# Moving a bias addition to VectorE, and reordering the small work of an attention stage

**Trace summary.** The page is one execution under the profiler, slowest core; times in us unless marked ns, Lnnn a source line. Parts: engine busy times, 40 slices in busy tenths (PEclk is TensorE's granted clock), DMA queues, the critical chain, the costliest instruction groups (busy, mean ns, idle before and its releaser), DMA issues. The chain is left out here.

```text
span 1845.0 us, 31424 instructions
## 1 busy us (share of the span) xinstructions
PE 1569.1 (85%) x11349; PEld 1457.6 (79%) x11349; DVE 1234.4 (67%) x2511; ACT 993.0 (54%) x2138; POOL 1012.3 (55%) x814
## 2 busy tenths in 40 slices
PE   7759999999999999999669999999998846699229
PEld 4449998888888888888669999999997836598129
DVE  2637677676767677667525666666668759558896
ACT  2636575656656565656345545555544424449562
POOL 2557676776858594959256776776665633100000
PEclk9959999999999999999879999999999978799659
DMA  6282101001000000000055555555544331003223
GB/s 213 77 287 87 35 3 34 19 18 35 18 30 24 26 27 24 13 18 19 30 187 165 147 139 141 141 135 150 136 131 126 90 82 43 26 1 126 83 67 110
DMA packets 86130, 150.46 MB, mean 82 GB/s; under 512 B 7992, under 2 KB 63608, under 8 KB 85720
## 3 DMA queue, kind: packets, MB, share of 16 engines
q1 hardware_dynamic: 75464, 134.62, 23.4%
q0 software_dynamic: 10512, 13.83, 4.4%
HBM read 111.88 MB, written 49.91 MB: 88 GB/s over the span
## 5 line engine op out<-in xcount | busy, mean ns | idle before, releaser
L1525 POOL TENSOR_TENSOR expert_w_low<-expert_raw,expert_w_high 128x768 fp32r<-128x768 f32 x152 | 288.5, 1946 | 174.1 <-ACT expert_w_high L1350 169.1
L827 ACT ACTIVATE expert_raw<-psum,neg_max 120x376 f32<-120x376 f32 (+2 forms) x384 | 176.3, 482 | 102.1 <-DVE neg_max L988 102.0
L656 PE MATMUL psum<-diag,expert_raw 128*128 128x128 f32 (+2 forms) x1536 | 200.5, 281 | 11.8 <-DVE pt_low L1004 11.8
L951 POOL TENSOR_TENSOR rotated<-expert_raw 128x376 f32<-128x376 f32 x128 | 128.2, 1002 | 134.7 <-ACT expert_raw L814 119.6
L1004 DVE TENSOR_TENSOR pt_low<-psum,pt_high 128x752 fp32r<-128x752 f32 x128 | 120.5, 941 | 118.5 <-ACT pt_high L836 117.3
L656 PEld LDWEIGHTS psum<-diag,expert_raw 128*128 128x128 f32 (+2 forms) x1536 | 182.8, 192 | 18.6 <-ACT expert_raw L814 11.5
L1497 DVE TENSOR_TENSOR expert_act_low<-expert_act,expert_act_high 128x384 fp32r<-128x384 f32 x152 | 140.2, 922 | 79.5 <-ACT expert_act_high L1388 79.5
L1388 ACT ACTIVATE expert_act_high<-expert_act 128x384 fp32r<-128x384 f32 x152 | 79.8, 525 | 203.9 <-DVE expert_act L1492 203.9
L1309 PE MATMUL psum<-slots_high,expert_w_high 128*128 128x384 f32 x608 | 160.3, 345 | 18.9 <-DVE expert_act L1492 17.7
L927 POOL TENSOR_TENSOR qk_low<-rotated,qk_high 128x376 fp32r<-128x376 f32 x128 | 136.1, 1063 | 60.9 <-ACT qk_high L820 58.9
L1309 PE MATMUL psum<-slots_low,expert_w_high 128*128 128x384 f32 x608 | 156.9, 339 | 0.0
(11 more groups left out here) (297 smaller groups left out, 4450.0 us busy)
## 6 DMA issues: line engine op xcount, KB each, us to landing
expert_raw<-in_experts SPq DMA_DIRECT2D x152, 384.0 KB, 3.1
x_slots<-in_c_slots SPq DMA_DIRECT2D x4, 3168.0 KB, 29.2
slot_rows<-x_slots SPq DMA_DIRECT2D x19, 396.0 KB, 4.6
up_spill<-held SPq DMA_DIRECT2D x5, 1128.0 KB, 5.0
held<-up_spill SPq DMA_DIRECT2D x5, 1128.0 KB, 5.7
attn_x<-tok_xt SPq DMA_DIRECT2D x6, 752.0 KB, 4.0
x_parts<-attn_x SPq DMA_DIRECT2D x6, 752.0 KB, 4.7
patch<-in_patches SPq DMA_DIRECT2D x8, 376.0 KB, 7.2
```

The lines of the kernel that those rows point to most:

```text
L656: last = pe.matmul(psum[0:nj, BANK_PT + bank, at:at + ni], probs[0:ni, h % 2, src:src + nj], diag[0:ni, h % 2, it, 0:ni], start=True, stop ...
L827: last = act.activation(probs[0:ni, h % 2, at:at + P * it + ni], score_bank(h % 2, it), ACT.Exp, bias=neg_max[0:ni, h % 2, it:it + 1], acc ...
L951: pool.tensor_tensor(rotated[:, k, :], raw[:, k, :], cos[:], ALU.mult).then_inc(rope_made, 1)
L1525: pool.tensor_tensor(w[1][:, g % RING, :], raw[:, g % RAW, :], w[0][:, g % RING, :].bitcast(F32), ALU.subtract).then_inc(w_low, 1)
```

**Timings so far.**

| | us |
|---|---|
| median of 3 executions | 1851.52 (1844.16 to 1861.87) |
| profiled execution, its own time | 1846.75 |
| its span in the trace | 1845.0 |
| TensorE busy | 1569.1 (85%) |
| VectorE busy | 1234.4 (67%) |
| GpSimd busy | 1012.3 (55%) |
| ScalarE busy | 993.0 (54%) |

**Computes.**

```python
# tokens: 8 batches of 376 tokens of 256 columns, from patches of 16x16
y = jnp.einsum('bpd,de->bpe', p, W) + b                    # b: the tokenizer bias
h = (y - mean(y)) * rsqrt(var(y) + EPS) * gamma + beta
# attention, 16 heads of 64, causal, rotary embedding on q and k
h = h + (softmax(mask(q @ k.T * scale)) @ v) @ Wo + bo     # q, k, v from layernorm(h)
# mixture of 4 experts, the best 2 of each token, their gates normalised
h = h + moe(layernorm(h))
# then, untouched here: a linear recurrence over time and a quantised feed-forward layer
```

**Modification.** In the token stage the bias is no longer a matmul of one row of ones with the bias row, accumulated ahead of the two real ones; VectorE adds it from PSUM into a new buffer `y` in SBUF, from which the statistics and the scaling read, and `y_made` frees the PSUM bank in place of `h_scaled`. In attention, `choose(b - 2)` moves from the head of VectorE's `begin` to behind the second residual; `scale_rows` is spread over the steps 0, 1 and 2, one tile in each; `keep_turned` goes ahead of `turned_high`, `out_high` ahead of the second `qk_split`, and `weigh` ahead of `turned_low`. The six scatters of a batch, issued in twos behind the projections 6, 8 and 10, are issued together behind projection 5, the last before the next batch begins.

```diff
@@ token stage, TensorE
                     if b >= 2:
-                        pe.wait_ge(h_scaled, b - 1)
+                        pe.wait_ge(y_made, b - 1)
                     for k in range(T):
                         n = TILE_ROWS[k]
-                        pe.matmul(tok_bank(b)[0:n, k, :], one_row[0:1, 0:n], per_col[0:1, 0, :], start=True, stop=False)
                         for c in range(2):
                             last = pe.matmul(tok_bank(b)[0:n, k, :], patch[:, c, TOK * b + P * k:TOK * b + P * k + n],
-                                             w[:, c, :], start=False, stop=(c == 1))
+                                             w[:, c, :], start=(c == 0), stop=(c == 1))
...
                 pe.wait_ge(w_in, 16)
-                pe.wait_ge(rows_in, 16)
-                pe.wait_ge(prepared, 3)
@@ token stage, ScalarE
-                        last = act.activation(h[0:n, b % 3, k, :], tok_bank(b)[0:n, k, :], ACT.Identity,
+                        last = act.activation(h[0:n, b % 3, k, :], y[0:n, u, k, :], ACT.Identity,
@@ token stage, VectorE
+                def biased(b):
+                    u, n = b % 2, TILE_ROWS[2]
+                    dve.wait_ge(tok_made, b + 1)
+                    if b >= 2:
+                        dve.wait_ge(h_scaled, b - 1)
+                    dve.tensor_tensor(y[:, u, 0:2, :], tok_bank(b)[:, 0:2, :],
+                                      per_col[:, 0:1, :].broadcast_to((P, 2, DIM)), ALU.add)
+                    ins = dve.tensor_tensor(y[0:n, u, 2, :], tok_bank(b)[0:n, 2, :], per_col[0:n, 0, :], ALU.add)
+                    ins.then_inc(y_made, 1)
+                    dve.wait_ge(y_made, b + 1)
...
-                dve.memset(one_row[:], 1.0).then_inc(prepared, 1)
...
                 first_turns()
+                dve.wait_ge(rows_in, 16)
                 for i in range(BATCH + 4):
                     if here(i):
-                        dve.wait_ge(tok_made, i + 1)
-                        stat(0, i, tok_bank(i))
+                        biased(i)
+                        stat(0, i, y[:, i % 2, :, :])
@@ attention, ScalarE
-                def scale_rows(b):
+                def scale_rows(b, tiles):
...
-                    for k in range(T):
+                    for k in tiles:
...
-                    turned_high(b, 2 * c + 1)
                     if b and c in ROUTE_X:
                         keep_turned(b - 1, ROUTE_X.index(c))
+                    turned_high(b, 2 * c + 1)
...
                     if projects:
                         raw_copy(b, ahead + 1)
+                    out_high(b, c)
+                    if projects:
                         qk_split(b, ahead)
-                    out_high(b, c)
-                    if b and c == 1:
-                        scale_rows(b - 1)
+                    if b and c < T:
+                        scale_rows(b - 1, (c,))
@@ attention, GpSimd
-        SCATTER_AT = (6, 8, 10)
+        SCATTER_AT = {5: [(k, j) for k in range(T) for j in range(2)]}
...
                         if b >= 2 and n in SCATTER_AT:
-                            scatter(b - 2, (SCATTER_AT.index(n),))
+                            scatter(b - 2, SCATTER_AT[n])
@@ attention, VectorE
                 def begin(b):
-                    if b >= 2:
-                        choose(b - 2)
                     for at, t in enumerate(VALUE_ORDER):
...
                         if b and at == 0:
                             add_bo(b - 1)
-                            for k in range(T):
-                                residual(b - 1, k)
+                            residual(b - 1, 0)
+                            residual(b - 1, 1)
+                            if b >= 2:
+                                choose(b - 2)
+                            residual(b - 1, 2)
                             stat(b - 1)
                             if b >= 2:
                                 place_rows(b - 2)
...
-                    turned_low(b, 2 * c + 1)
                     if b and c == ROUTE_LOGITS:
                         weigh(b - 1)
+                    turned_low(b, 2 * c + 1)
```

More of the change, by code:

```diff
@@ L98, in tokens_in @@
         per_col = sb("tok_rows", [P, 4, DIM])
-        one_row = sb("tok_ones", [P, P])
+        y = sb("tok_y", [P, 2, T, DIM])
         h = sb("tok_h", [P, 3, T, DIM])
@@ L114, in tokens_in @@
         summed, std_made, rstd_made = ([sem(f"tok_{n}{i}") for i in range(2)] for n in ("summed", "std_made", "rstd_made"))
-        (w_in, rows_in, tok_made, h_scaled, h_gained, h_made, x_made, x_turned, x_high, x_kept, w_high, w_low_dve,
+        (w_in, rows_in, tok_made, y_made, h_scaled, h_gained, h_made, x_made, x_turned, x_high, x_kept, w_high, w_low_dve,
          w_low_pool, step, decayed, rooted, prepared, cleared, tables_in) = (
             sem(f"tok_{n}") for n in
-            "w_in rows_in tok_made h_scaled h_gained h_made x_made x_turned x_high x_kept w_high w_low_dve "
+            "w_in rows_in tok_made y_made h_scaled h_gained h_made x_made x_turned x_high x_kept w_high w_low_dve "
             "w_low_pool step decayed rooted prepared cleared tables_in".split())
@@ L344, in _ @@
                     dve.memset(moments[i][:], 1.0).then_inc(prepared, 1)
-                dve.memset(one_row[:], 1.0).then_inc(prepared, 1)
                 dve.memset(tables["ones_b"][:], 1.0)
                 dve.memset(rows[:], 0.0)
-                dve.wait_ge(prepared, 3)
+                dve.wait_ge(prepared, 2)
                 first_turns()
+                dve.wait_ge(rows_in, 16)
                 for i in range(BATCH + 4):
                     if here(i):
-                        dve.wait_ge(tok_made, i + 1)
-                        stat(0, i, tok_bank(i))
+                        biased(i)
+                        stat(0, i, y[:, i % 2, :, :])
                     if here(i - 4):
@@ L913, in _ @@
                 deviation(LAST)
-                scale_rows(LAST)
+                scale_rows(LAST, range(T))
                 keep_turned(LAST, 0)
@@ L928, in qk_split, with scatter @@
                                        qk[0][:, c % 2, k, :].bitcast(F32), ALU.subtract).then_inc(qk_ready, 1)
-                def scatter(b, tiles):
+                def scatter(b, pieces):
                     u = b % 2
@@ L936, in scatter @@
                     pool.wait_ge(x_made, T * (b + 1))
-                    for k in tiles:
+                    for k, j in pieces:
                         n = TILE_ROWS[k]
[L939 to L942, removed]
+                        pool.indirect_dma_start(
+                            x_slots, bass.IndirectOffsetOnAxis(ap=slots_u[0:n, u, j, k:k + 1], axis=0),
+                            rows[0:n, u, k, :], None).then_inc(scattered[u], 16)
                 for part in range(2):
@@ L959, in _ @@
                         if b >= 2 and n in SCATTER_AT:
-                            scatter(b - 2, (SCATTER_AT.index(n),))
+                            scatter(b - 2, SCATTER_AT[n])
                 qk_split(LAST, 2 * PAIRS - 1)
                 for b in (LAST - 1, LAST):
-                    scatter(b, range(T))
+                    scatter(b, [(k, j) for k in range(T) for j in range(2)])
                 for u in range(2):
```

**Forecast.** TensorE was taken to bound the kernel where the change acts; 1851.5 us less 8 us in the token stage and 7 us in attention gave 1836.5, called 1837 us, between 1820 and 1853 us.

**Outcome.** New time over old: 0.973, so faster.

| | before | changed |
|---|---|---|
| median, us | 1849.14 of 4 (1844.16 to 1861.87) | 1801.19 of 4 (1798.13 to 1803.89) |
| ratio, 95% interval | | 0.973 (0.9677 to 0.9783) |
| span of the profiled execution | 1845.0 | 1801.1 |
| first projection matmul of attention starts at | 110.3 | 88.1 |
| first matmul of the expert tiles starts at | 938.8 | 894.9 |

The kernel is 48 us faster. The two starts divide the profiled 43.9 us: 22.2 us are gained ahead of attention, 21.7 us in it, and nothing behind it. The last row is the time from one change of batch to the next, by the starts of `row_shift` on VectorE: 99.3 to 99.5 us before, 95.6 to 95.7 us after (one of 97.7).

What follows compares the result with a forecast made beforehand.

Steps and rivals of the forecast that it cites:

- moves the work about 14 us forward: Token stage: dropping two one-row bias matmuls a tile saves 3.7 us a batch over four TensorE-paced batches, about 14 us.
- gives back some 6 us: Token stage: VectorE's bias addition, about 1.3 us a batch, loses some 6 us once VectorE sets the pace; net about 8.
- the waits for pt_low, attn_h and odds: Attention: of TensorE waits of 11.5, 6.2 and 5.3 us within reach, the reordering was to save 8, 6 and 4 us.
- The reason given for pt_low: Attention: scaling the rows one tile a step keeps ScalarE from holding back a conversion; 8 us taken.
- choosing needs 4.2 us to the mask: Attention, behind the second residual: TensorE waits 1.4 us for the mask at six changes; with later followers, 11 us back.
- should cost nothing: Attention: the six scatters fall into the 16.12 us for which GpSimd waits at the change of batch, at no cost.
- The forecast of 7 us: Attention: net gain of about 7 us from savings of 8, 6 and 4 us less 11 us back.

Runs made afterwards that it cites:

- small orders: Changed kernel with rows scaled at once, turned rows kept behind the probabilities, second split ahead of the output copy, odds weighed behind the subtraction put back: 1811.71 us, ratio 0.9803.

**Why the prediction was wrong.**

The direction was right, the size was not: 1837 us were forecast, in a range from 1820 to 1853 us, and 1801.2 us were measured, a gain of 48 us in place of about 15.

The main cause of the gain in the token stage, 22 of the 44 us between the profiled executions, is the rate of TensorE. Before, until about 60 us, it ran its matmuls at half rate, four of 128x256 in 2.08 us; without the one-row matmuls twelve took 2.76 us. Making the bias matmul 128 rows deep in the old kernel, with nothing else changed, took the kernel from 1847.0 to 1823.0 us, while moving the bias to VectorE alone gave 1824.5 us. So it was the depth of one matmul in three that held the rate down, not the number of the matmuls. The main cause of the other 22 us, in attention, is idle time of TensorE that went: it was busy 757.9 us there before and 758.0 us after, while 34 us of its old waits disappeared and 13 us of new ones came.

**Step: the stage without the one-row matmuls "moves the work about 14 us forward", and VectorE "gives back some 6 us", net 8 us.** This step failed; the token stage gave 22 us. It charged the one-row matmuls with their own 1.22 us a tile and left the other four at 2.08 us, which the trace of before itself contradicted: the same four take 1.13 us after 61 us. I treated the first rate as given. With that, TensorE was through with the first four batches at 22.2 us, not 48.6, after which VectorE and ScalarE were the busier engines (8.57 and 6.40 of 10 us from 23 to 33 us, TensorE 2.88), and the first projection of attention started at 88.1 us, not 110.3. VectorE's addition was sized well (1.3 us a batch forecast, 1.09 us measured), but it gave nothing back: the stage with the bias matmul deepened, and no addition on VectorE, was over no sooner (first projection at 88.3 us).

The Trainium skill, page "TensorE: Matmul & The Clock Gate", section "What's actually happening", says that the clock gate is set by how busy TensorE has been and that activity releases it. This trace agrees only in part: TensorE was busy 10.00 of 10 us from 43 to 53 us by the profile and four of its matmuls still took 2.08 us, not the 1.13 us of later, and the granted clock read 1.00 all the while. That the half rate was the lower level of the clock is therefore not shown, since the reading is 1.00 also in the first slow tiles of the run with the deep bias matmul. What is shown is that the same stream ran at half rate up to 60 us with one-row matmuls and at full rate from 16.6 us with 128-row ones.

**Step: the waits for pt_low, attn_h and odds would give 8, 6 and 4 us.** Direction right, a little small: they gave 11.5, 6.2 and 5.3 us, 23 in place of 18. The waits for qk_low (6.2 us) and router_x (5.1 us), which I left out, went too: 11.3 us without a term in the sum. The reason given for pt_low, three rows scaled in a row ahead of a conversion, failed as a cause by itself: with them scaled at once again and all else changed, the kernel took 1801.6 us, no more, and even with all small orders put back that wait came to 3.4 us, not 11.8. Putting back all small orders together cost 10.5 us.

**Step: choosing needs 4.2 us to the mask, so TensorE waits 1.4 us at six changes, and 11 us come back.** This step failed: nothing came back. Choosing took 4.2 us because GpSimd was rotating beside it; moved to where GpSimd stands still it took 1.2 us, and put back at its old place 3.2 us. At the change of batch at 490 us the mask stood ready at 485.8 us, 1 us before the third output projection ended, and TensorE waited for it at none of the changes. The Trainium skill, "GPSIMD Engine Reference", section "1. Specifications", says that GpSimd shares its SBUF interfaces with VectorE, with contention for VectorE operations with two SBUF inputs. This trace agrees: 0.21 us for one such operation with GpSimd idle, 0.89 us beside it. With choosing back at its old place, 1799.3 us, the total did not change measurably, so its move alone is not what made the kernel faster.

**Step: the six scatters "should cost nothing".** Failed as well, the other way. Their slots were ready only 8.7 us into GpSimd's idle time, and the last scatter ended at 497.6 us, while the input of GpSimd's next rotation was ready at 496.4 us. With them came a stop of 1.9 us on VectorE ahead of the row maxima, a wait of 1.7 us on TensorE and 0.7 us of gaps in a middle batch. Scattered in twos the stop and the gaps were absent and the kernel took 1803.6 us, since the twos cost 2.5 us a batch for qk_low and 1.1 us for pt_low. The two ways are nearly even.

Sum in attention, over the whole stage of both kernels: 34.3 us of the old waits went (11.5 + 6.2 + 5.3 + 6.2 + 5.1); against them, the wait for pt_low ahead of the mixing matmuls grew from 4.4 to 13.7 us, 3.3 us came as gaps, and one wait for ScalarE grew by 0.6 us. That leaves 21.1 us, against 21.7 us between the two starts. The forecast of 7 us had 18 us for the first three, nothing for the next two, 11 us lost to choosing in place of none, and nothing for the new waits in place of 13 us.

What stays open is how the gain in attention divides over the moves. Put back one at a time, the small orders cost 10.5 us, the scatters 2.4 (not clear of the scatter of the runs) and choosing nothing, 13 of the 23 us. The rest needs more than one of them at once, or is hidden by the falls of the clock, which differ from run to run (six of six batches in the changed kernel, three with choosing at its old place, none with the scatters in twos); no run separated the two. What the stop during and after the last scatter waits for is open too: the profile names no releaser.

**What to carry to other kernels.**

Before costing a matmul by its row, look whether the same shape runs at another duration elsewhere in the trace. If it does, ask what holds the rate down. If matmuls of one row stand in the stream, making them deep is the cheapest trial. Small VectorE operations are sized by what GpSimd does beside them, so a move changes their price. Several waits of 1 us may be worth more removed together than one by one: here the parts put back singly account for 13 of 23 us.

**What was not expected of the hardware.**

- With one-row matmuls among deep ones, a third of the stream, TensorE went at half rate up to about 60 us, through 47 us of unbroken work; the same stream with 128-row matmuls reached the full rate at 16.6 us. The half rate ended at about 60 us with the one-row matmuls still there, and what ended it is not shown. The granted clock showed 1.00 throughout, so durations have to be read beside it.
- With the one-row matmuls the kernel scattered from 1842.0 to 1853.8 us over seven executions, and from 1845.6 to 1849.3 us over seven others; with 128 rows from 1822.3 to 1823.9 us over four. That the moment at which the rate rises varies between executions would explain it, but only one was traced.
- A fall of the granted clock to 0.50 for some 3 us followed a wait of 1.7 us on TensorE, after shorter ones. It came in six of six batches of the changed kernel, but in only two of six where the rows were scaled at once, with waits no shorter, so the wait alone does not decide it. There was none with the scatters in twos, whose longest wait in a middle batch was 1.1 us. With choosing at its old place a batch with a fall was about 1.6 us longer than one without.
- An operation on 48 elements per partition took 0.2 us on VectorE alone and 0.8 to 1.0 us beside GpSimd.
